# Slot attention and experts: a new order of transfers, engines and PSUM banks ahead of the rounds, and a changed step

**Profiler page.** One profiled execution on the slowest core, in us unless ns is written; L12 is line 12 of the kernel. 1 busy time (PEld: TensorE's weight loads), 2 busy tenths in 40 slices (PEclk: granted clock), 3 DMA queues, 4 the chain that ended last, 5 costly groups with the idle time before them and its releaser, 6 DMA issues.

```text
span 245.8 us, 3794 instructions
## 1 busy us (share of the span) xinstructions
PE 225.6 (92%) x1063; PEld 170.8 (70%) x1063; DVE 200.5 (82%) x462; ACT 178.9 (73%) x386; POOL 111.3 (45%) x101
## 2 busy tenths in 40 slices
PE   5699799999999999878988999999999999999993
PEld 4577686877677776656655866788667886678871
DVE  5669978888988888957999998979989799785561
ACT  2477889999999998947767456776767776687760
POOL 7722246565665555202257630546415454245640
PEclk9799889999999999979999999999999999999998
DMA  5970000000000000000000000010000100001001
GB/s 151 327 216 0 3 1 0 0 3 1 0 0 0 0 1 0 3 0 0 1 0 0 3 1 0 0 45 0 1 1 0 43 0 0 0 3 43 0 0 43
DMA packets 8142, 5.47 MB, mean 22 GB/s; under 512 B 464, under 2 KB 7616, under 8 KB 8128
## 3 DMA queue, kind: packets, MB, share of 16 engines
q1 hardware_dynamic: 6880, 4.71, 6.7%
q10 hardware_dynamic: 1248, 0.59, 0.9%
HBM read 4.26 MB, written 1.05 MB: 22 GB/s over the span
## 4 chain that ended last, share of the span: by engine, by line
PE 32%; issue 22%; DVE 17%; ACT 12%; POOL 12%; DMA 2%; ACTq 1%; DVEq 0%; POOLq 0%
POOL g_lo L348 8%; PE bank L1024 6%; PE bank L1026 5%; PE bank L1025 5%; DVE work L1007 4%; PE bank L1074 3%; DMA gru_nat<-in_L_xattn_gru_wih_dram 2%; DVE attn L701 2%; PE bank L1081 2%; PE bank L1075 2%; PE bank L1057 2%; POOL rms L306 2%; ACT work L379 2%; ACT rms_b L443 2%; ACT work L421 2%
## 5 line engine op out<-in xcount | busy, mean ns | idle before, releaser
L348 POOL TENSOR_TENSOR g_lo<-work,g_hi 128x512 fp32r<-128x512 f32 x40 | 52.5, 1316 | 67.4 <-ACT g_hi L553 67.2
L553 ACT ACTIVATE g_hi<-work 128x512 fp32r<-128x512 f32 x72 | 45.3, 629 | 25.4 <-DVE work L1007 24.6
L1007 DVE TENSOR_TENSOR work<-work,bank 128x512 f32<-128x512 f32 x64 | 43.4, 681 | 13.2 <-ACT work L577 12.1
L577 ACT ACTIVATE work<-bank 128x512 f32<-128x512 f32 x72 | 42.1, 589 | 7.7 <-PE bank L1026 7.5
L1024 PE MATMUL bank<-g_lo,w_hi 128*128 128x512 f32 x72 | 30.2, 420 | 4.3 <-DVE g_lo L934 1.7
L1024 PE MATMUL bank<-in_lo,w_hi 128*128 128x512 f32 (+1 forms) x72 | 29.8, 413 | 0.0
L1025 PE MATMUL bank<-g_hi,w_lo 128*128 128x512 f32 x72 | 28.5, 395 | 0.0
L1025 PE MATMUL bank<-in_hi,w_lo 128*128 128x512 f32 (+1 forms) x72 | 28.4, 395 | 0.0
L1026 PE MATMUL bank<-g_hi,w_hi 128*128 128x512 f32 x72 | 28.4, 395 | 0.0
L1026 PE MATMUL bank<-in_hi,w_hi 128*128 128x512 f32 (+1 forms) x72 | 28.4, 394 | 0.0
L934 DVE TENSOR_TENSOR g_lo<-work,g_hi 128x512 fp32r<-128x512 f32 x32 | 22.4, 700 | 3.2 <-ACT g_hi L553 2.9
(11 more groups left out here) (157 smaller groups left out, 532.7 us busy)
## 6 DMA issues: line engine op xcount, KB each, us to landing
x_tok<-in_x_dram SPq DMA_DIRECT2D x4, 256.0 KB, 5.1
w_ffn<-in_L_ffn_Wu_dram SPq DMA_DIRECT2D x1, 1024.0 KB, 8.6
out_dram<-h_t SPq DMA_DIRECT2D x4, 256.0 KB, 2.3
w_ffn<-in_L_ffn_W_dram SPq DMA_DIRECT2D x2, 128.0 KB, 7.6
gru_nat<-in_L_xattn_gru_wih_dram ACTq DMA_DIRECT2D x1, 192.0 KB, 5.7
gru_nat<-in_L_xattn_gru_whh_dram ACTq DMA_DIRECT2D x1, 192.0 KB, 7.5
ctx_tok<-in_ctx_dram SPq DMA_DIRECT2D x1, 154.0 KB
ctx_tok<-in_ctx_dram SPq DMA_DIRECT2D x1, 64.0 KB
```

The lines of the kernel that those rows point to most:

```text
L348: nc.gpsimd.tensor_tensor(g_lo[:, f % HLR, :], gc[:, f % GR, :], g_hi[:, f % HLR, :].bitcast(fp32), ALU.subtract).then_inc(g_lo_ready, 1)
L553: nc.scalar.activation(g_hi[:, f % HLR, :], src[:, f % GR, :], ACT.Copy).then_inc(g_hi_ready, 1)
L577: nc.scalar.activation(g[:, f % GR, :], UP[f % UPR][:], ACT.Gelu).then_inc(gelu_done, 1)
L1007: nc.vector.tensor_tensor(gc[:, f % GR, :], g[:, f % GR, :], CB[e % 2][:], ALU.mult).then_inc(scaled, 1)
```

**Starting point.**

| what | value |
|---|---|
| median of 3 runs | 246.92 us |
| profiled execution, its span | 247.5 us, 245.8 us |
| TensorE, VectorE, ScalarE, GpSimd busy | 92%, 82%, 73%, 45% |
| mean granted TensorE clock | 0.976 of full speed |
| DMA packets, bytes | 8142, 5.47 MB |

**Computes.**

```python
def attention(slots, P):                    # slots = layernorm(x), P = context
    Pn = rmsnorm(P, input_w)
    k_proj, v_proj = Pn @ Wk.T, Pn @ Wv.T
    for _ in range(3):
        q = rmsnorm(slots, slot_w) @ Wq.T
        attn = softmax(q @ k_proj.T * SCALE, axis=-2)     # over the slots
        attn = attn / (attn.sum(-1, keepdims=True) + EPS)
        slots = gru_cell(attn @ v_proj, slots, Wih, Whh, bih, bhh)
    return slots
x = x + attention(layernorm(x), ctx)
x = x + experts(layernorm(x))               # shared FFN + top 2 of 8 experts
```

**Modification.** The step: `rms_b` gets two buffers, so that the attention weights no longer wait for its copy; TensorE takes the reset gate's hidden product first, then context, scores, sums, factors in that order. The copy of 32 attention rows goes from ScalarE to a DMA from SBUF to SBUF, the high half of the FFN part from VectorE to ScalarE. FFN weights arrive in nine parts, two steps ahead, and the first eight steps are unrolled.

Ahead of the rounds: Wk, Wq and Wih are asked for before the small rows, Wv and Whh by another queue; 32 value rows per batch are moved by DMA; low halves of the first slots read PSUM; one normalisation goes to GpSimd; banks and orders change, and three groups of idle matmuls go.

```diff
-        rms_b = sb("rms_b", [P, S])
+        rms_b = sb("rms_b", [P, 2, S])
-        VALS = [bank[4], bank[0], bank[0], bank[7]]
+        VALS = [bank[6], bank[2], bank[7], bank[0]]
+        VTURN = {0: 1, 1: 2, 3: 3, 2: 4}
+        FIRST = [bank[7], bank[5], bank[3], bank[7]]
 sync:
+            sp.dma_start(wv_nat[:], Wv).then_inc(in_wv, 16)
+            sp.dma_start(gru_nat[:, 3:6, :], Whh.rearrange("(a p) d -> p a d", p=P)).then_inc(in_gru[1], 16)
             for b in range(1, B):
+                if b == 2:
+                    sp.wait_ge(in_gru[0], 16)
...
+            def move_vals(b):
+                sp.wait_ge(vals_ready, VTURN[b])
+                sp.dma_start(vals_y[AGAIN2, b, :].bitcast(fp32), vals_x[LOW2, b, :].bitcast(fp32)).then_inc(vals_moved[b], 16)
+            def move_weights(k):
+                sp.wait_ge(attn_hi_ready, k + 1)
+                sp.dma_start(attn_y[AGAIN2, k % 2, :].bitcast(fp32), attn_x[LOW2, k % 2, :].bitcast(fp32)).then_inc(attn_moved, 16)
+            load_part(0)
+            move_vals(0)
+            load_part(1)
+            move_vals(1)
+            sp.wait_ge(pads_zeroed, 1)
+            move_weights(0)
+            move_vals(3)
+            move_vals(2)
+            load_part(2)
+            for k in range(1, STEPS):
+                move_weights(k)
+                if k + 2 <= LAST:
+                    load_part(k + 2)
...
 gpsimd:
             variance_to_rstd(2, 2)
+            normalise(2, 0)
+            variance_to_rstd(3, 3)
...
 scalar:
+            act.dma_start(wk_nat[:], Wk).then_inc(in_wkq, 16)
+            act.dma_start(wq_nat[:], Wq).then_inc(in_wkq, 16)
+            act.dma_start(gru_nat[:, 0:3, :], Wih.rearrange("(a p) d -> p a d", p=P)).then_inc(in_gru[0], 16)
             act.dma_start(rows[0:3, :], bih.rearrange("(a d) -> a d", d=D)).then_inc(in_rows, 16)
...
-            def attn_again(b):
-                nc.scalar.activation(attn_y[AGAIN2, b % 2, :], attn[LOW2, :], ACT.Copy).then_inc(attn_moved, 1)
+            def high_weights(k):
+                part = bass.ds(k * WPART, WPART)
+                act.wait_ge(in_part[k], 32 if k in (0, 4) else 16)
+                nc.scalar.activation(w_hi[:, part], w_ffn[:, part], ACT.Copy).then_inc(w_hi_ready, 1)
 body:
                 candidate(k - 1, (b - 1) % 2)
-                attn_again(b)
                 act.wait_ge(rn_ready, k)
                 gate_hidden(k)
                 gate_reset(k)
+                if on(1, LAST):
+                    high_weights(k)
 vector, body:
                 dve.wait_ge(sum_spread, k + 1)
+                weights(k, b % 2)
                 if on(1, STEPS - 2):
                     dve.wait_ge(scores_done, k + 2)
                     dve.wait_ge(rms_copied, k + 2)
-                weights(k, b % 2)
...
 tensor, body:
+                pe.wait_ge(r_act, k)
+                hidden(RB, 0, b, False)
                 pe.wait_ge(z_act, k)
                 hidden(ZB, 1, b, False)
                 pe.wait_ge(hn_act, k)
                 hidden(HNB, 2, b, True).then_inc(hn_done, 1)
-                pe.wait_ge(r_act, k)
-                hidden(RB, 0, b, False)
                 fill(0)
                 if on(1, STEPS - 2):
                     sum_weights(k, b)
                 fill(1)
-                if on(1, STEPS - 3):
-                    scores(k + 2, (b + 2) % B)
-                pe.wait_ge(attn_moved, k + 1)
+                pe.wait_ge(attn_moved, 16 * (k + 1))
                 pe.wait_ge(attn_split, k + 1)
                 context(RB, 0, b, False).then_inc(r_done, 1)
                 if on(1, STEPS - 3):
+                    scores(k + 2, (b + 2) % B)
+                if on(1, STEPS - 2):
+                    spread_sums(k)
+                if on(1, STEPS - 3):
                     spread_rms(k + 2, rms)
                 fill(2)
-                if on(1, STEPS - 2):
-                    spread_sums(k)
                 context(ZB, 1, b, False).then_inc(z_done, 1)
...
 tensor, ahead of the rounds:
-            idle(bank[7], 3)
-            turn_norm(0, 0, bank[6])
-            turn_gru(1)
+            turn_norm(0, 0, FIRST[0])
...
-            idle(bank[7], 3)
             pe.wait_ge(valw_ready, 1)
             project_values(0)
-            idle(bank[7], 4)
```

More of the change, by code:

```diff
@@ L191, in slot_attention_moe_kernel @@
         CB = [bank[5], bank[6]]
-        in_ctx, in_rows, in_wkq, in_wv, in_wg, in_ffn, out_stored = sems(
-            "in_ctx in_rows in_wkq in_wv in_wg in_ffn out_stored")
+        in_ctx, in_rows, in_wkq, in_wv, in_wg, out_stored = sems(
+            "in_ctx in_rows in_wkq in_wv in_wg out_stored")
+        in_part = [sem(f"in_part{n}") for n in range(LAST + 1)]
+        vals_moved = [sem(f"vals_moved{b}") for b in range(B)]
         in_gru = [sem(f"in_gru{n}") for n in range(2)]
@@ L251, in _, with load_part @@
[L251 to L255, removed]
+            def load_part(n):
+                up = lambda e, k: sp.dma_start(w_up[:, FH * (1 + e):FH * (1 + e + k), :].rearrange("p (e h) f -> p e (h f)", e=k),
+                                               Wu[e:e + k].rearrange("e d f -> d e f")).then_inc(in_part[n], 16)
+                if n == 0:
+                    sp.dma_start(w_up[:, 0:FH, :], W1.rearrange("d (h f) -> d h f", f=P)).then_inc(in_part[n], 16)
+                    up(0, 1)
+                elif n < 4:
+                    up(2 * n - 1, 2)
+                elif n == 4:
+                    up(E - 1, 1)
+                    sp.dma_start(w_down[:, 0:FH, :], W2.rearrange("(h f) d -> f h d", f=P)).then_inc(in_part[n], 16)
+                else:
+                    e = 2 * (n - 5)
+                    sp.dma_start(w_down[:, FH * (1 + e):FH * (3 + e), :],
+                                 Wd[e:e + 2].rearrange("e (h f) d -> f (e h) d", f=P)).then_inc(in_part[n], 16)
@@ L256, in _ @@
+            move_vals(1)
[8 more added lines that the diff above has]
+                    load_part(k + 2)
+                if k == LAST - 1:
+                    sp.dma_start(wg_sb[:], Wg).then_inc(in_wg, 16)
             for c in range(B):
@@ L311, in first_factors, with normalise @@
                 nc.gpsimd.tensor_tensor(first_rms[:, s, :], first_arg[:, s, :], powers[:], ALU.pow).then_inc(rms_ready, 1)
+            def normalise(n, slot):
+                pool.wait_ge(ln_rstd, n + 1)
+                pool.wait_ge(ln_turned, n - 1)
+                for j in range(NT):
+                    last = nc.gpsimd.tensor_scalar(xn_tok[:, slot, j, :], x_tok[:, n * NT + j, :], mv[:, n, j, 0:1],
+                                                   ln_r[:, n, j:j + 1], ALU.subtract, ALU.mult)
+                last.then_inc(ln_scaled, 1)
             variance_to_rstd(0, 0)
@@ L322, in _ @@
             low_half(2, 2)
[L323 to L326, removed]
+            for k in range(1, LAST + 1):
+                body(k, k % B, None)
             for k in range(LAST + 1, STEPS - 1):
@@ L372, in first_slots @@
                 act.wait_ge(ln_turned, b + 1)
-                nc.scalar.activation(h_t[:, b, :], bank[6 + b % 2][:], ACT.Copy).then_inc(ln_copied, 1)
+                if b < 2:
+                    act.wait_ge(lo_ready, b + 1)
+                nc.scalar.activation(h_t[:, b, :], FIRST[b][:], ACT.Copy).then_inc(ln_copied, 1)
             def mean_squares(n):
@@ L392, in vals_high @@
             def vals_high(b):
-                act.wait_ge(vals_done, b + 1)
+                act.wait_ge(vals_done, VTURN[b])
                 nc.scalar.activation(vals_y[:, b, :], VALS[b][:, 0:GATES], ACT.Copy,
@@ L398, in vals_top @@
             def vals_top(b):
-                act.wait_ge(vals_moved, b + 1)
+                act.wait_ge(vals_moved[b], 16)
                 nc.scalar.activation(vals_x[0:M, b, :], vals_y[0:M, b, :].bitcast(fp32), ACT.Copy).then_inc(vals_set, 1)
@@ L470, in _ @@
                                      accum_out=ctx_ss[:, b:b + 1]).then_inc(ctx_squared, 1)
+            act.wait_ge(gru_turned, 1)
+            nc.scalar.activation(wih_t[:], bank[4][:, 0:GATES], ACT.Copy).then_inc(wih_ready, 1)
             act.wait_ge(ctx_turned, 1)
-            nc.scalar.activation(ctx_t[:], bank[3][:], ACT.Copy).then_inc(ctx_copied, 1)
+            nc.scalar.activation(ctx_t[:], bank[0][:], ACT.Copy).then_inc(ctx_copied, 1)
             act.wait_ge(keyw_done, 1)
             act.wait_ge(cols_copied, 1)
-            nc.scalar.activation(key_w[:], bank[1][:, 0:D], ACT.Copy, scale=cols[:, 7:8]).then_inc(keyw_ready, 1)
-            act.wait_ge(gru_turned, 1)
-            nc.scalar.activation(wih_t[:], bank[4][:, 0:GATES], ACT.Copy).then_inc(wih_ready, 1)
+            nc.scalar.activation(key_w[:], bank[6][:, 0:D], ACT.Copy, scale=cols[:, 7:8]).then_inc(keyw_ready, 1)
             first_high(0)
-            first_slots(0)
-            act.wait_ge(gru_turned, 2)
-            nc.scalar.activation(whh_hi[:], bank[0][:, 0:GATES], ACT.Copy).then_inc(whh_hi_ready, 1)
             act.wait_ge(keys_done, 1)
```

(148 more changed lines are left out.)

25 lines of the change are left out of this document (6 added, 19 removed).

**Effect.** The kernel now needs 5.2% less time.

| | before | after |
|---|---|---|
| median | 248.09 us (4 runs) | 234.87 us (4 runs, 233.84 to 237.43) |
| ratio to before | | 0.9484, 95% interval 0.9363 to 0.9604 |
| profiled span | 245.8 us | 233.6 us |
| mean granted TensorE clock | 0.976 | 0.993 |

The ratio is that of the fast runs alone: the one of 237.43 us, over 1.5% above the fastest, is left out. The two timelines, cut at the same instructions, give the 12.2 us between the spans. The "nth weights" is the start of the nth product on VectorE that writes `attn`, and the "first expert product" the first of TensorE that reads `in_lo` and `w_hi`.

What follows compares the result with a forecast made beforehand. It took the engines' own work as floor in the steps (ScalarE, TensorE nearly full) and VectorE as full in the preparation. About 2.5 us there plus 3 us in the steps gave 241.4 us, 8 times in 10 between 237 and 246.

Steps and rivals of the forecast that it cites:

- a chain from the power on GpSimd: In the steps: power on GpSimd (1.50 us) leads to the RMS factors' copy (0.60 us), for which the attention weights wait.
- the floor: In the steps: the engines' own work, ScalarE and TensorE nearly full, limits the gain to 0.3 to 0.4 us a step.
- strongest way to a slower kernel: DMA moves land later than the copies, context product and value rows wait, the preparation's clock falls: 248 us or worse.
- 1 us of clock: Preparation: TensorE may run at half clock for longer without the idle products; 1 us taken back.
- the idle products: Preparation: idle products on TensorE go, 1.39 us for one group, partly filler; no separate saving given.
- The term of the transfers: Preparation: weights TensorE first needs are asked for ahead of the small rows, worth another microsecond.
- The term of VectorE: Preparation: full VectorE loses four row moves and one normalisation, gains one PSUM copy; 1.5 to 2 us gained.

**Why the prediction was right in its direction and wrong in its size.**

**The main cause.** The kernel fell from 248.09 to 234.87 us chiefly because the attention weights no longer wait for the copied RMS factors. With the weights alone put back behind that wait (and the one for the scores, which ends earlier) the new kernel took 241.74 us; the profiled span grew by 7.4 us, 3.39 us of it by the start of the fourth weights, 3.47 us in the six steps behind (7.17 us each, against 6.59 us without the wait and 7.18 us in the kernel before), 0.57 us in the two steps after those. Of the 3.39 us up to about 1.6 us may be clock, an estimate from the granted clock between 20 us and the fourth weights (0.87 with the wait, 0.92 without); in the steps it was 1.00 in both. The executions with the highest mean clocks, 0.997 with the wait and 0.999 without, took 239.75 and 233.84 us, 5.9 us apart. The second cause is that 32 attention rows come by DMA and not through ScalarE: it takes 3.67 us out of the stretch between the last weights and the first expert product. The other 1.1 us are left when 7.4 and 3.67 us are taken from the 12.2 us by which the span fell. The wait was not taken out of the kernel before by itself, so its price is shown in the new order only.

**The two need each other in the steps.** With rows and FFN high half back on their old engines, but no wait and the new order, the kernel took 251.64 us, slower than before, with 8.27 us a step (7.69 us in the one of the six at clock 1.00): the context product, which now stands ahead of the scores and the sums, waited up to 1.0 us for ScalarE's row copy. With the high half alone put back it took 236.23 us at 6.59 us a step. So it is the rows by DMA that let the new order work. With the wait and TensorE's old order put back and the rows left on DMA it took 242.57 us at 7.38 us a step, with both undone 245.05 us at 7.16 us. The effects don't add up. The traces of the last two differ in ScalarE's program: with the rows on DMA, the FFN high half is ScalarE's and stands ahead of its copy of the factors, and the weights waited 0.83 us for that copy instead of 0.59 us, about what the steps differ by. No run moved the high half alone in that order.

**The steps: right wait, wrong floor.** The prediction named the wait, the double buffer and the order of sums and factors, and said 0.3 to 0.4 us a step, 3 us in all, because ScalarE and TensorE were nearly full. It also had the copy of the factors end a chain from the power on GpSimd, 1.50 us. That holds for two of the eight steps between 36 and 90 us before; in the other six the power took 1.01 us, and the copy of the factors stood behind the reset gate on ScalarE, whose context product had waited for the copy of the 32 rows. What failed here is the floor. Each step gained 0.59 us, and 4.4 us went between the second and the twelfth weights. ScalarE was busy 37.94 us of the 40 between 40 and 80 us before, which at 7.18 us a step is 6.81 us; after, 38.39 us of 40 at 6.59 us is 6.32 us, for as many large operations. Start to start, two of its neighbours took 0.80 us before (59.11 to 59.91 us) and 0.57 us after (53.33 to 53.90 us), with spans of 0.69 and 0.71 us: the spans overlap when the work behind them is ready, so a busy share of 95% held slack. The Trainium skill, in Perfetto Trace Analysis, Identifying the Most-Contended Engine, calls occupancy a fair measure of how close ScalarE is to its limit. By that rule 6.81 us would have been the least a step could take; the trace disagrees, at 6.59 us, and the measurement decides. After, TensorE is busy 40.00 us of those 40, and the chain that ended last stays on it from 48 to 70 us: the floor is TensorE's, at 6.59 us.

**The rows by DMA: no loss, and a gain that was left out.** The prediction's strongest way to a slower kernel was that these rows would land late. They land 2.0 us after issue (median; 3.3 us at most), and over all twelve steps the context products waited 0.3 us for them, in the last step. The Trainium skill, in SBUF — State Buffer, The DMA setup-cost knee, gives a fixed cost of roughly 2 us for a transfer; the median agrees. But the prediction expected nothing from about 104 us on, as the experts keep their code, and left out the end of the last step, which lies behind that. There the old copy stood behind the expert input and the candidate in ScalarE's program, and TensorE waited 2.44 us for it. The stretch took 9.94 us before, 6.27 us after, 9.62 us with rows and high half on their old engines, 9.96 us with the whole step undone, and 6.26 us with the high half alone put back.

**The preparation: undersized, for a wrong reason.** The prediction said 2.5 us: 1.5 to 2 us from a lighter VectorE, 1 us from the transfers, less 1 us of clock, which makes 1.5 to 2 us; the rest must be the idle products, whose saving it gave no number. By the second weights 4.88 us were gone. The term of the transfers was mis-sized: their new order alone, in the kernel before, brought the second weights from 31.93 to 28.58 us, 3.35 us. The term of VectorE was not tested by itself. Its busy time up to the second weights fell from 22.51 to 21.00 us, and its full stretch moved forward (9.45 us busy between 10 and 20 us, 6.69 us between 20 and 30 us). But with the whole new preparation under the old step the second weights came at 29.82 us, later than the 28.58 us of the transfers alone, and with only the wait back at 31.44 us, almost as late as before, some of it at a granted clock of 0.53. The new preparation puts the scores of that step behind two gates' context products, so with the wait the weights stand behind those too. Against the kernel before, the loss by the clock didn't come: the granted clock was 1.00 in the first 20 us (0.93 and 0.90 before), 0.83 from 20 to 30 us (0.95 before), 1.00 from 30 to 35 us (0.75 before). With the idle products kept and only the transfers reordered it was 1.00 up to 40 us; what their removal cost was not tried.

**The range.** 237 to 246 us missed 234.87 us for three terms. The largest is the stretch from the last weights to the first expert product, which was given nothing and gained 3.7 us. The preparation gave 4.9 us for 2.5 us, and the steps, from the second to the twelfth weights, 4.4 us for 3 us. The experts took 0.7 us more.

**What to carry to other kernels.**

Ask of each wait whether the instruction reads what it waits for; a wait that guards the next instruction and stands one place too early can cost a lot, 3.5 us in six steps here. A new order on one engine can make whatever now stands ahead of the chain critical, so move that producer in the same change: here the new order with the row copy and the FFN high half left on their old engines took 251.64 us, against 248.09 us before. And follow a small copy to the places where the program around it is different, such as the last step, where one row copy behind three other operations cost about 3.7 us.

**What the runs showed of the hardware.**

A busy share of 95% on ScalarE (37.94 us of 40) wasn't its limit: a step with as many large operations went from 6.81 to 6.32 us of busy time on it when they followed each other more closely.

The normalisation that went to GpSimd, four operations of 128x128 with one tensor input each, took 3.13 us there and 1.11 us on VectorE in the kernel before. The Trainium skill, in GPSIMD Engine Reference, Engine selection, calls one-input operations roughly line-rate on GpSimd; here each took 0.79 us, and the measurement decides.

The power on GpSimd, 128x4, took 1.01 us in most steps of both kernels, and 1.50 or 1.56 us in two of the eight between 36 and 90 us before, with the same operands. A single row is not the typical step.

With the transfer order alone changed, 3.6 us were gained by the first expert product (114.07 to 110.45 us) but only 1.1 us of the span; the granted clock was 0.77 from 110 to 120 us and 0.83 from 130 to 140 us, against 1.00 in both windows of the kernel before. The cause of the lower clock stays open.
